# Rotating q and k of the local layers together on VectorE, with GpSimd adding and scaling both

**Profile.** One profiled execution on the slowest core, in us unless ns is written; L12 is line 12 of the kernel. 1 busy time (PEld: TensorE's weight loads), 2 busy tenths in 40 slices (PEclk: granted clock), 3 DMA queues, 4 the chain that ended last, 5 costly groups with the idle time before them and its releaser, 6 DMA issues.

```text
span 354.2 us, 6739 instructions; the slowest of 8 cores (345.0 to 354.2 us)
## 1 busy us (share of the span) xinstructions
PE 299.5 (85%) x2438; PEld 205.6 (58%) x2438; DVE 262.1 (74%) x538; ACT 215.2 (61%) x570; POOL 173.9 (49%) x295
## 2 busy tenths in 40 slices
...
DMA packets 4833, 10.52 MB, mean 30 GB/s; under 512 B 448, under 2 KB 3264, under 8 KB 4544
## 3 DMA queue, kind: packets, MB, share of 16 engines
...
HBM read 5.88 MB, written 0.52 MB: 18 GB/s over the span
## 4 chain that ended last, share of the span: by engine, by line
PE 56%; DVE 24%; ACT 10%; issue 5%; POOL 1%; DVEq 0%; ACTq 0%
PE psum L1345 7%; PE psum L1165 7%; PE psum L1200 5%; ACT local_own L797 5%; PE psum L1117 5%; PE psum L1187 5%; DVE local_own L526 5%; PE psum L1306 4%; PE psum L1327 4%; PE psum L1318 3%; PE psum L1268 3%; DVE local_own L997 2%; PE psum L1296 2%; PE psum L1168 2%; PE psum L1245 2%
## 5 line engine op out<-in xcount | busy, mean ns | idle before, releaser
L664 POOL TENSOR_TENSOR local_own<-local_own,rden 128x512 f32<-128x512 f32 x32 | 34.3, 1093 | 50.1 <-DVE rden L1029 50.1
L919 DVE TENSOR_REDUCE causal_own<-psum 128x2 f32<-128x1024 f32 (+3 forms) x44 | 48.3, 1125 | 9.3 <-PE psum L1168 9.1
L797 ACT ACTIVATE local_own<-psum,neg_max 128x128 f32<-128x128 f32 x128 | 46.4, 418 | 5.5 <-DVE neg_max L1017 5.5
L723 ACT ACTIVATE causal_own<-psum 128x512 f32<-128x512 f32 x80 | 43.5, 608 | 9.6 <-PE psum L1187 8.9
L595 POOL TENSOR_TENSOR idle<-idle 128x1 f32<-128x1 f32 x80 | 16.2, 203 | 53.7 <-ACT causal_own L723 52.7
L1268 PE MATMUL psum<-ident,local_own 128*128 128x128 f32 x128 | 23.4, 344 | 14.4 <-DVE local_own L526 14.4
L650 POOL TENSOR_TENSOR local_own<-raw,tabs 128x512 f32<-128x512 f32 x16 | 22.1, 1380 | 25.2 <-ACT raw L772 23.9
L1165 PE MATMUL psum<-causal_kT,causal_qT 128*128 128x384 f32 (+3 forms) x128 | 31.5, 354 | 1.0 <-DVE causal_own L919 1.0
L797 ACT ACTIVATION_READ_ACCUMULATOR local_own<-psum,neg_max 128x1 f32 x128 | 31.8, 256 | 0.0
L1117 PE MATMUL psum<-ident,causal_own 128*128 128x128 f32 x120 | 20.6, 307 | 12.5 <-DVE causal_own L912 8.0
L1187 PE MATMUL psum<-causal_qmT,causal_kT 128*128 128x256 f32 (+3 forms) x128 | 29.8, 344 | 1.0 <-ACT causal_own L723 0.9
...
## 6 DMA issues: line engine op xcount, KB each, us to landing
...
```

Of the source, the lines that this page charges most:

```text
L664: pool.tensor_tensor(probs[b][:, h % 4], probs[b][:, h % 4], rden[b][:, h, :].rearrange("p (i a) -> p i a", a=1).to_broadcast([P, TT, P]), ...
L723: act.activation(probs_c[b][:, f % SLOTS], bank, ACT.Exp, scale=SCALE1).then_inc(read, 1)
L797: last = act.activation(probs[b][:, h % 4, i, :], bank[:, a, i * P:(i + 1) * P], ACT.Exp, bias=neg_max[b][:, h, i:i + 1], accum_out=sums[b ...
L919: dve.tensor_reduce(qpack[b][:, i, js[0]:js[-1] + 1, two, NEG_MAX].rearrange("p j g -> p g j"), bank[:, :, 0:len(js) * w].rearrange("p g ( ...
```

**Timings so far.**

| what | value |
| --- | --- |
| time, median of 3 runs | 355.7 us (355.41 to 356.07) |
| profiled execution, span of its slowest core | 354.2 us |
| spans of the 8 cores in it | 345.0 to 354.2 us |
| TensorE busy | 299.5 us (85%) |
| VectorE busy | 262.1 us (74%) |
| ScalarE busy | 215.2 us (61%) |
| GpSimd busy | 173.9 us (49%) |
| VectorE, GpSimd busy in 164 to 178 us (layer 0, element 1) | 13.65, 13.48 of 14 us |
| VectorE, GpSimd busy in 230 to 256 us (layer 1, element 0) | 24.94, 21.77 of 26 us |
| VectorE, GpSimd busy in 256 to 284 us (layer 1, element 1) | 26.19, 22.03 of 28 us |

**Computes.**

```python
def _layer(x, wqkv, qs, ksc, wo, lg, lb, w1, b1, w2, b2):
    h = shift_token(x)
    q, k, v = jnp.split(h @ wqkv, 3, axis=-1)      # then split into 8 heads of 64
    q = l2norm(q) * qs
    k = l2norm(k) * ksc
    q, k = rotary_xpos(q, k)
    o = local_attention(q, k, v)
    x = x + o @ wo                                 # then shift, layer norm, gated feed-forward
...
def rotary_xpos(q, k):
...
    q = q * cos * scale + rotate_half(q) * sin * scale
    k = k * cos / scale + rotate_half(k) * sin / scale
```

**Change tried.** VectorE multiplies q and k of a tile by the tables in three operations on both at once, out of PSUM, into `qk` and into one of two buffers `crossed_qk`. GpSimd adds the two products of both in one operation of 128x1024, and after `newton` it scales both in another of 128x1024. ScalarE's copy of q, VectorE's addition for k and VectorE's scalings of k and q go. VectorE waits for an addition on GpSimd two tiles back before it overwrites `crossed_qk`. In `ORDER` the new tasks stand where old ones of the same tile stood, and the other tasks keep their order. The remaining edits move some one-time waits to whichever task comes first, with the same effect.

```diff
@@ ScalarE: one function removed
-            def raw_(l, b, i):
-
-                n = plan.count("raw", i, l, b)
-                wait(act, q_roped, n - RAW_SLOTS)
-                bank, _ = to_read(act, "project_qk", i, l, b)
-                act.copy(raw[:, (n - 1) % RAW_SLOTS], bank[:, 0]).then_inc(q_copied, 1)
@@ GpSimd
-            def rope_q(l, b, i):
...
-                for dst, src, table in rope_parts(l, b, i, 0, raw[:, (place - 1) % RAW_SLOTS]):
-                    last = pool.tensor_tensor(dst, src, table, ALU.mult)
-                last.then_inc(q_crossed, 1)
-                pool.wait_ge(q_crossed, n)
-                pool.tensor_tensor(qk[b][:, i, 0], qk[b][:, i, 0], crossed_qk[:, 0], ALU.add).then_inc(q_roped, 1)
-
-            def scale_q(l, b, i):
-
-                pool.wait_ge(q_roped, plan.count("rope_q", i, l, b))
+            def rope_add(l, b, i):
+
+                until_read(pool, "project_qk", i, l, b)
+                pool.tensor_tensor(qk[b][:, i], qk[b][:, i], crossed_of(i, l, b), ALU.add).then_inc(roped, 1)
+
+            def scale(l, b, i):
+
+                pool.wait_ge(roped, plan.count("rope_add", i, l, b))
                 pool.wait_ge(dve_step, plan.steps_done("newton", 0, l, b))
-                scale_heads(pool, l, b, i, 0).then_inc(q_scaled, 1)
+                a = qk[b][:, i].rearrange("p x (h d) -> p (x h) d", d=DH)
+                at = i * 2 * HEADS
+                by = rs[b][:, at:at + 2 * HEADS].rearrange("p (h a) -> p h a", a=1).to_broadcast([P, 2 * HEADS, DH])
+                pool.tensor_tensor(a, a, by, ALU.mult).then_inc(scaled, 1)
@@ VectorE
-            def rope_k(l, b, i):
...
-                for dst, src, table in rope_parts(l, b, i, 1, bank[:, 1]):
-                    last = dve.tensor_tensor(dst, src, table, ALU.mult)
-                last.then_inc(read, 1)
-                until_read(dve, "project_qk", i, l, b)
-                dve.tensor_tensor(qk[b][:, i, 1], qk[b][:, i, 1], crossed_qk[:, 1], ALU.add).then_inc(k_roped, 1)
-
-            def lengthen_q(l, b, i):
-                dve.wait_ge(q_roped, plan.count("rope_q", i, l, b))
-                scale_heads(dve, l, b, i, 0).then_inc(q_lengthened, 1)
+            def rope(l, b, i):
+
+                n = plan.count("rope", i, l, b)
+                dve.wait_ge(squared, plan.count("square", i, l, b))
+                bank, read = to_read(dve, "project_qk", i, l, b)
...
+                wait(dve, roped, n - CROSSED_SLOTS)
...
+                of, crossed_ = by_head(bank), by_head(crossed_of(i, l, b))
+                dve.tensor_tensor(by_head(qk[b][:, i]), of, table(0, slice(0, DH)), ALU.mult)
+                dve.tensor_tensor(crossed_[:, :, :, first], of[:, :, :, second], table(1, first), ALU.mult)
+                dve.tensor_tensor(crossed_[:, :, :, second], of[:, :, :, first], table(1, second), ALU.mult).then_inc(read, 1)
-            def scale_k(l, b, i):
-                dve.wait_ge(k_roped, plan.count("rope_k", i, l, b))
-                scale_heads(dve, l, b, i, 1).then_inc(k_scaled, 1)
@@ TensorE: turn_q and turn_k both wait for
+                pe.wait_ge(scaled, plan.count("scale", i, l, b))
@@ ORDER, layer 1 of element 1, after the inverse lengths
-limit:0:1:1 row_max:0:1:0 scores:1:1:0:pb seed:0:1:1 newton:0:1:1 exp:0:1:0 lengthen_q:1:1:1 scale_k:2:1:1 exp:1:1:0
-turn_q:1:1:1:s2 scale_q:2:1:1 lengthen_q:3:1:1 turn_k:2:1:1:s3 scale_k:3:1:1 turn_q:3:1:1:s1 scale_q:0:1:1 copy_k:2:1:1
...
+rope_add:3:1:1 shift_v:0:1:1 limit:0:1:1 row_max:0:1:0 scores:1:1:0:pb seed:0:1:1 newton:0:1:1 exp:0:1:0 scale:1:1:1 scale:2:1:1
+exp:1:1:0 turn_q:1:1:1:s2 scale:3:1:1 turn_k:2:1:1:s3 turn_q:3:1:1:s1 scale:0:1:1 copy_k:2:1:1 invert:0:1:0 turn_q:2:1:1:s0
```

More of the change, by code:

```diff
@@ L60 @@
 WINS = T // WIN
-RAW_SLOTS = 3
+CROSSED_SLOTS = 2
 FFN_W1 = PAIRS * D
@@ L72 @@
 chunk = lambda c: P if c < HC - 1 else HREST
-VECTOR_TILES = (1, 3)
 PAIR_BANKS, SINGLE_BANKS = ("pa", "pb"), ("s0", "s1", "s2", "s3")
@@ L164 @@
 low:1:0:0 causal_values:8:0:1:s3 causal_exp:24:0:1 tables:0:0:0 causal_select:27:0:1 square:0:0:0 causal_select:24:0:1
[L165 to L168, removed]
+project_qk:1:0:0:pb square_sums:0:0:0 causal_scores_t:33:0:1:s1 causal_scores_t:31:0:1:s0 causal_exp:33:0:1
@@ L169 @@
+causal_scores_t:32:0:1:s2 causal_values:9:0:1 causal_exp:32:0:1 rope:0:0:0 rope_add:0:0:0 causal_scores_t:30:0:1:s1 square:1:0:0
+causal_values:10:0:1 project_v:0:0:0:s2 causal_exp:31:0:1 causal_values:11:0:1 square_sums:1:0:0 causal_scores_t:38:0:1:s0
+project_qk:2:0:0:pa copy_v:0:0:0 causal_copy_o:2:0:1 causal_select:33:0:1 rope:1:0:0 rope_add:1:0:0 causal_exp:38:0:1
 causal_select:31:0:1 causal_scores_t:37:0:1:s2 causal_exp:30:0:1 causal_scores_t:35:0:1:s3 causal_select:32:0:1
-causal_scores_t:36:0:1:s0 causal_select:38:0:1 square:2:0:0 causal_scores_t:39:0:1:s1 causal_select:30:0:1 rope_q:1:0:0
@@ L171 @@
[L171 to L180, removed]
+causal_scores_t:36:0:1:s0 causal_select:38:0:1 square:2:0:0 causal_scores_t:39:0:1:s1 causal_select:30:0:1 causal_exp:36:0:1
@@ new lines @@
+square_sums:2:0:0 project_qk:3:0:0:pb causal_exp:39:0:1 rope:2:0:0 rope_add:2:0:0 causal_exp:35:0:1 causal_scores_t:34:0:1:s0
+project_v:1:0:0:s1 square:3:0:0 causal_o_turn:1:0:1:s3 copy_v:1:0:0 causal_divide:1:0:1 causal_values:12:0:1:s1 causal_exp:34:0:1
+square_sums:3:0:0 causal_select:39:0:1 causal_exp:37:0:1 causal_select:35:0:1 causal_o_turn:2:0:1:s3 causal_select:36:0:1
+project_v:2:0:0:s0 rope:3:0:0 rope_add:3:0:0 causal_select:37:0:1 project_v:3:0:0:s2 copy_v:2:0:0 causal_select:34:0:1
@@ new lines @@
+copy_v:3:0:0 causal_values:13:0:1 causal_divide:2:0:1 shift_v:0:0:0 causal_values:14:0:1 limit:0:0:0 seed:0:0:0
+causal_values:15:0:1 newton:0:0:0 causal_copy_o:3:0:1 causal_o_turn:3:0:1:s0 scale:1:0:0 causal_divide:3:0:1 turn_q:1:0:0:s2
+scale:2:0:0 causal_attn_turn:0:0:1:s3 copy_q:1:0:0 scale:0:0:0 turn_k:2:0:0:s1 causal_copy_attn:0:0:1 scale:3:0:0 turn_k:0:0:0:s0
+copy_k:2:0:0 causal_out_project:0:0:1:s2 copy_k:0:0:0 ffn_shift:0:0:0:s3 causal_out_bias:0:0:1 causal_variance:1:0:1
+turn_k:1:0:0:s1 turn_k:3:0:0:s0 copy_k:1:0:0 copy_k:3:0:0 turn_q:2:0:0:s2 causal_seed:1:0:1 ffn_gain:0:0:0 turn_q:3:0:0:s1
@@ L192 @@
[L192 to L219, removed]
@@ L225 @@
-row_max:2:1:0 turn_k:0:1:1:s3 p_turn:0:1:0:s1 p_turn:1:1:0:s2 copy_k:0:1:1 invert:1:1:0 scores:3:1:0:pb exp:4:1:0 weigh:3:1:0
-weigh:2:1:0 copy_k:1:1:1 exp:5:1:0 p_turn:2:1:0:s3 row_max:3:1:0 p_turn:3:1:0:s0 copy_p:2:1:0 scores:0:1:1:pa copy_p:0:1:0
-invert:2:1:0 pass_p:3:1:0 exp:6:1:0 weigh:5:1:0 weigh:4:1:0 copy_p:1:1:0 exp:7:1:0 values:1:1:0:s3 row_max:0:1:1 values:0:1:0:s1
-exp:0:1:1 invert:3:1:0 weigh:7:1:0 scores:1:1:1:pb copy_o:1:1:0 weigh:6:1:0 exp:1:1:1 copy_o:0:1:0 invert:0:1:1 p_turn:5:1:0:s0
@@ L239 @@
-hidden:2:1:0:s1 rstd_turn:0:1:1:s0 product:2:1:0 down:1:1:0 normalise:0:1:1 down:2:1:0 gate:0:1:1:s2 last_variance:0:0:0
-hidden:0:1:1:s1 gelu:0:1:1 gate:1:1:1:s0 last_seed:0:0:0 product:0:1:1 hidden:1:1:1:s2 gelu:1:1:1 down:0:1:1:s1 last_rstd:0:0:0
-last_finish:0:0:0 last_finish:1:0:0 last_store:0:0:0 gate:2:1:1:s0 product:1:1:1 gelu:2:1:1 last_store:1:0:0 hidden:2:1:1:s3
-down:1:1:1 product:2:1:1 down:2:1:1 last_variance:0:0:1 last_seed:0:0:1 last_rstd:0:0:1 last_finish:0:0:1 last_finish:1:0:1
@@ L243 @@
-last_store:0:0:1 last_store:1:0:1
+p_turn:5:0:0:s2 h:1:0:1 p_turn:2:0:0:s0 low:1:0:1 copy_p:5:0:0 project_v:0:0:1:s1 square_sums:0:0:1 copy_p:2:0:0
+project_v:3:0:1:s3 copy_v:0:0:1 rope:0:0:1 rope_add:0:0:1 values:1:0:0:s2 square:1:0:1 copy_v:3:0:1 project_v:2:0:1:s0
+square_sums:1:0:1 ffn_center:1:1:0:s1 copy_o:1:0:0 copy_v:2:0:1 project_qk:2:0:1:pb ffn_copy:1:1:0 rope:1:0:1 rope_add:1:0:1
+shift_v:0:0:1 ffn_center:0:1:0:s3 square:2:0:1 p_turn:4:0:0:s2 ffn_copy:0:1:0 square_sums:2:0:1 project_qk:3:0:1:pa copy_p:4:0:0
@@ new lines @@
+rope:2:0:1 rope_add:2:0:1 values:2:0:0:s0 square:3:0:1 copy_o:2:0:0 square_sums:3:0:1 scores:3:0:0:pb rope:3:0:1 rope_add:3:0:1
+out:0:0:0:s1 limit:0:0:1 row_max:3:0:0 seed:0:0:1 out:1:0:0 newton:0:0:1 exp:6:0:0 out:2:0:0 scale:1:0:1 scale:0:0:1 exp:7:0:0
+turn_q:1:0:1:s3 scale:2:0:1 turn_k:0:0:1:s2 scale:3:0:1 turn_k:2:0:1:s0 copy_q:1:0:1 invert:3:0:0 copy_k:0:0:1 turn_q:3:0:1:s3
+copy_k:2:0:1 weigh:7:0:0 turn_q:2:0:1:s2 copy_q:3:0:1 turn_k:1:0:1:s0 copy_q:2:0:1 weigh:6:0:0 turn_k:3:0:1:s3 copy_k:1:0:1
@@ new lines @@
+turn_q:0:0:1:s2 copy_k:3:0:1 p_turn:7:0:0:s0 copy_q:0:0:1 p_turn:6:0:0:s3 pass_p:7:0:0 scores:0:0:1:pa copy_p:6:0:0
+values:3:0:0:s2 row_max:0:0:1 scores:1:0:1:pb exp:0:0:1 copy_o:3:0:0 exp:1:0:1 out:3:0:0 row_max:1:0:1 scores:2:0:1:pa
+invert:0:0:1 residual:0:0:0 exp:2:0:1 weigh:0:0:1 weigh:1:0:1 exp:3:0:1 stat_turn:0:0:0:s0 row_max:2:0:1 p_turn:0:0:1:s3
+p_turn:1:0:1:s2 copy_p:0:0:1 scores:3:0:1:pb invert:1:0:1 variance:0:0:0 exp:4:0:1 weigh:2:0:1 weigh:3:0:1 copy_p:1:0:1 exp:5:0:1
+p_turn:2:0:1:s1 row_max:3:0:1 p_turn:3:0:1:s3 copy_p:2:0:1 values:0:0:1:s0 rstd_seed:0:0:0 invert:2:0:1 pass_p:3:0:1 exp:6:0:1
@@ new lines @@
```

(89 more changed lines are left out.)

35 lines of the change are left out of this document (8 added, 27 removed).

**Effect.** Slower: a run takes 1.0% more time than it did.

The changed kernel takes 359.73 us (median of 5 runs, 359.03 to 361.26) against 355.75 us before (5 runs, 355.41 to 356.07): the ratio is 1.010, 95% interval 1.0075 to 1.0126. The kernel is slower, by about 1%. The profiled execution took 359.1 us; its slowest core spans 357.4 us.

A forecast was written before the change was run, and what follows sets the result against it. VectorE, busy nearly throughout the q and k stages, was taken to lie on the chain ending last. 1 us off in each of three stages and 1 us added in layer 0, element 0 gave 2 us less: 353.5 us, range 346 to 361.

The forecast's parts named there:

- VectorE's prices: Joint rotation per tile on VectorE: 1.22 + 2 x 0.68 us; balance 1.6 us less a tile, 26 us over 16 tiles.
- The inverse lengths come 1 to 3 us earlier: Stages making q and k: less VectorE work and no wait behind the q copy bring the inverse lengths 1 to 3 us earlier.
- a tenth of a microsecond saved on each tile: VectorE before the inverse lengths: the change saves a tenth of a microsecond a tile; the rest falls behind them.
- a wait behind ScalarE's copy of q: On the chain in the q and k stages: VectorE waits about 1 us behind this copy, which the change saves.
- Four scalings on GpSimd take 8.7 to 11.6 us: After the inverse lengths: a GpSimd queue of four at 2 x 1.09 to 2 x 1.45 us each, against 7.2 us at least on VectorE.
- The last transpose's input comes up to 2 us later: After the inverse lengths: the longer scaling queue delays the last transpose's input by up to 2 us, counted from the lengths.
- One microsecond more in layer 0, element 0: Layer 0 of element 0: 1 us added because the causal output projection waits behind the third scaling.
- The way to the other side: GpSimd's 1,024-wide operations keep 1.45 us per 512; stages wait 11.6 us, weighting comes late: about 361 us; slower by over 0.2%: 0.38.

**Why the prediction was wrong.**

The forecast was 353.5 us, in a range of 346 to 361, with a chance of 0.52 for faster. The kernel came out slower, at 359.73 us. The time lies in the range; the direction was wrong. Two steps failed: the gain that the forecast counted on did not come, and the loss arose in a place that it did not look at.

- **VectorE's prices: right.** The forecast had 1.22 us and two times 0.68 us for the joint rotation of a tile; the trace shows 1.213 and 0.678. It had 26 us less work for VectorE; its busy time fell by 23.9 us.
- **The inverse lengths come 1 to 3 us earlier: this step failed.** On one core (core 3), from the first sum of squares to the inverse lengths took 19.8, 16.7, 19.6 and 18.3 us in the four stages before, and 19.0, 16.9, 20.7 and 19.9 us after. The forecast named two sources of the gain, and neither is there. It counted a tenth of a microsecond saved on each tile ahead of the lengths; by its own prices VectorE's rotation and addition take 0.68 + 2 x 0.41 + 0.94 = 2.44 us of a tile before and 1.22 + 2 x 0.68 = 2.58 us after, which is 0.14 us more. And it took about 1 us of the chain for a wait behind ScalarE's copy of q. That piece, called "issue" by the chain, is VectorE's own sum of squares, which runs from 171.04 to 172.26 us on the core of the page before (start us, length us, instruction, idle time before it and what ended it):

```profile
171.04 1.22 DVE L983 TENSOR_REDUCE ss<-sq 128x16 f32<-128x1024 f32 x1 [0.22 <-ACT sq L765]
```

The chain after, which has no copy of q any more, has the same piece between the sum of squares and the rotation (start us, length us, what):

```profile
268.66 1.07 issue
269.73 1.21 DVE local_own L966
```

So all that VectorE lost stood behind the lengths. With the scaling put back as it was and the rest of the change kept, the time was the one before (ratio 1.0011, 0.9986 to 1.0036).

- **Four scalings on GpSimd take 8.7 to 11.6 us: too much.** They took 7.47 us, 1.87 us each. The 1.45 us for half a tile had been measured while VectorE scaled beside it; VectorE no longer does. The Trainium skill, "SBUF — State Buffer", section "Who interferes with whom", says that a VectorE instruction with two inputs in SBUF contends with a GpSimd instruction that reads SBUF, and that one with at most one SBUF input, outside the two-port modes, doesn't. The traces agree: VectorE's scaling of 128x512 with both inputs in SBUF took 635 ns at the least and 1,524 ns in the median in the kernel before, where GpSimd worked beside most of them, whereas the joint rotation out of PSUM took its 1,213 ns beside GpSimd's additions.
- **The last transpose's input comes up to 2 us later, and the stretch grows by no more: this step failed.** In layer 0, element 1, the input came only 0.2 us later after the lengths. But the forecast let the stretch end with that input, and did not ask how many transposes were still to run then. They are eight of about 0.9 us each, and their order was kept. It asks for a half (q or k) of four different tiles first, which suited halves scaled one by one. With whole tiles from one queue, TensorE waited 0.74 us before each of three and had 4.3 us of transposes left after the last scaling, where 1.8 us had been left before. From the lengths to the first row maximum of the scores the stage took 14.3 us instead of 11.7, and the stage of layer 1, element 1, took 11.9 us instead of 8.5. That these 2.6 and 3.4 us are not far from the forecast's 2 is luck: it had them for a longer queue.
- **One microsecond more in layer 0, element 0: near the number, by luck.** From the lengths to the scores this stage took 1.3 us more (16.0 against 14.7 on core 3). The forecast put that down to the causal output projection behind the third scaling, but TensorE did not wait there. GpSimd's joint addition of tile 3 now stands ahead of the last masking operations of the other element's causal attention. On core 3 these ended at 130.4 us instead of 126.1, TensorE stood idle 4.2 us until then, and the first of the eight transposes started at 134.9 us instead of 132.6. This is read from the traces; no run moved the addition.
- **The way to the other side: near the time, not the mechanism.** It gave about 361 us by scalings at 1.45 us per half tile. They ran at 0.96 us per half.

The main cause, then: the change delivers q and k of a tile together, and TensorE's kept order takes them from different tiles. With the order of the transposes alone changed to go tile by tile, and GpSimd's queue as long as before (7.48 us), the kernel took 355.08 us against 360.41 for the changed kernel and 355.62 for the kernel before, on one chip. Taking the queue away cures it as well: with the same 128x1024 scalings on VectorE the ratio to the kernel before was 1.0013 (0.9996 to 1.0029). That last run also suggests why nothing was gained: in layer 0, element 1, the scalings took 4.63 us there, but the eight transposes behind them took 7.34 us on TensorE without a gap, so this stretch had no more than about half a microsecond to give.

What stays open: the granted clock between lengths and scores was lower on core 3 in the two stages of element 1 after (0.64 and 0.54, means over its two levels of 1.2 and 2.4 GHz) than before (0.71 and 0.69), and came back with the reordered transposes (0.71 and 0.69). In layer 0, element 1, the transposes took 9.8 us from the first to the last in the changed kernel and 7.0 us reordered; 2.2 us of the difference are the three waits, and 0.6 us the transposes themselves, which were slower. For the other stages, and so for the whole 5.3 us, idle time and clock were not separated.
